# Two-layer mixture-of-experts kernel: routed experts' down projection as three float32r products per chunk, its weights split for every slot

**Trace summary.** How to read it: one execution, slowest core, us unless ns; L and a number is a source line. 1 busy time by engine, 2 the same in 40 slices (tenths; PEclk the granted TensorE clock), 3 DMA queues, 4 the chain that set the end, 5 groups by cost and what they waited for, 6 DMA issues and landing times.

```text
span 1153.3 us, 19047 instructions
## 1 busy us (share of the span) xinstructions
PE 1047.4 (91%) x5100; PEld 811.1 (70%) x5101; DVE 568.6 (49%) x1146; ACT 313.1 (27%) x596; POOL 351.4 (30%) x524
## 2 busy tenths in 40 slices
PE   7997979989999999999999999999799999999900
PEld 5676768767676666767667888888687887888700
DVE  5669833342222323222236554777556744666434
ACT  4412222243333333333333222333311111111100
POOL 0104120132222222222205542121333335767175
PEclk9998889989999999999999999999899999999955
DMA  9402153225333323333227885444644456999886
GB/s 324 170 19 92 64 182 128 101 74 207 103 102 98 109 91 109 100 100 103 97 92 233 268 277 180 128 140 135 214 152 146 152 159 221 315 330 316 262 271 226
DMA packets 96375, 189.95 MB, mean 165 GB/s; under 512 B 10232, under 2 KB 30712, under 8 KB 96200
## 3 DMA queue, kind: packets, MB, share of 16 engines
q1 hardware_dynamic: 69912, 104.65, 25.6%
q0 software_dynamic: 24400, 81.02, 23.8%
q10 hardware_dynamic: 2016, 3.67, 0.9%
HBM read 129.27 MB, written 60.03 MB: 164 GB/s over the span
## 4 chain that ended last, share of the span: by engine, by line
PE 82%; DVE 7%; DMA 4%; issue 2%; POOL 1%; ACT 1%; DVEq 0%; SPq 0%; POOLq 0%; ACTq 0%
PE ps_gu L973 31%; PE ps_o L973 23%; PE ps_o L1081 11%; PE ps_xT L892 5%; PE ps_hT L892 3%; PE ps_gu L892 2%; DMA fin_z<-ffn_slots,token_col 2%; PE ps_yT L892 2%; DVE r_hot_lo L1731 1%; DVE r_hot_hi L1732 1%; PE ps_r L1125 1%; POOL fin_z L736 1%; PE ps_yT L1125 1%; PE ps_o L921 1%; PE ps_yT L1156 1%
## 5 line engine op out<-in xcount | busy, mean ns | idle before, releaser
L973 PE MATMUL ps_o<-ffn_w,rows_T 128*128 x936 | 238.7, 404 | 2.5 <-DVE rows_T L1747 1.7
L973 PE MATMUL ps_gu<-gu_w,rows_T 128*128 x852 | 217.4, 404 | 0.1
L973 PEld LDWEIGHTS ps_o<-ffn_w,rows_T 128*128 128x128 f32 x936 | 171.5, 190 | 39.3 <-issue 3.8
L973 PEld LDWEIGHTS ps_gu<-gu_w,rows_T 128*128 128x128 f32 x852 | 155.9, 190 | 33.2 <-issue 1.0
L1747 DVE TENSOR_TENSOR rows_T<-ps_xT,rows_T 128x512 fp32r<-128x512 f32 x134 | 92.4, 689 | 161.9 <-ACT rows_T L1299 161.7
L973 PE MATMUL ps_gu<-sh_w,rows_T 128*128 128x512 f32 x576 | 149.7, 411 | 1.4 <-ACT rows_T L1299 1.4
L1081 PE MATMUL ps_o<-down_w,hid_T 128*128 x284 | 133.8, 594 | 1.1 <-ACT hid_T L1299 0.6
L743 POOL COPY slot_col<-idx 128x1 uint32 (+1 forms) x149 | 29.3, 197 | 343.5 <-PE ps_xT L892 298.0
L973 PEld LDWEIGHTS ps_gu<-sh_w,rows_T 128*128 128x128 f32 x576 | 108.4, 195 | 25.0 <-ACT rows_T L1299 1.9
L1299 ACT ACTIVATE rows_T<-ps_xT 128x512 fp32r<-128x512 f32 x134 | 80.6, 602 | 115.3 <-PE ps_xT L892 115.3
L973 PE MATMUL ps_o<-sh_w,s_hid_T 128*128 128x512 f32 x384 | 98.0, 401 | 1.1 <-ACT s_hid_T L1299 1.1
(11 more groups left out here) (178 smaller groups left out, 1250.6 us busy)
## 6 DMA issues: line engine op xcount, KB each, us to landing
ffn_slots<-res SPq DMA_DIRECT2D x78, 256.0 KB, 3.2
cond_slots<-res SPq DMA_DIRECT2D x71, 256.0 KB, 2.0
x_in<-in_x SPq DMA_DIRECT2D x8, 1024.0 KB, 7.8
we_raw<-in_L_ffn_We SPq DMA_DIRECT2D x32, 256.0 KB, 4.6
out<-fin_o SPq DMA_DIRECT2D x32, 256.0 KB, 4.1
p_rows<-res SPq DMA_DIRECT2D x16, 256.0 KB, 2.0
down_w<-in_L_cond_w_down POOLq DMA_DIRECT2D x4, 1024.0 KB, 6.4
c_p<-p_rows SPq DMA_DIRECT2D x16, 256.0 KB, 4.3
```

The costliest lines, as they stand in the source:

```text
L973: ins = pe.matmul(dst, lhs(l, c), rhs(r, c), start=n == 0, stop=n == len(steps) - 1)
```

**Timings so far.**

| what | value |
|---|---|
| time, median of 3 runs | 1153.33 us (1151.47 to 1156.86) |
| span of the profiled execution (its own time is the 1153.33 us run) | 1153.3 us |
| PE busy | 1047.4 us (91%) |
| PE weight loads busy | 811.1 us (70%) |
| DVE busy | 568.6 us (49%) |
| ACT busy | 313.1 us (27%) |
| chain that ended last, by engine | PE 82%, DVE 7%, DMA 4% |
| stage of the 71 slots | from about 240 to 607 us |

**Computes.**

```python
gp = _leaky(jnp.einsum('th,ehm->etm', x, w_gate))
up = jnp.einsum('th,ehm->etm', x, w_up)
y_all = jnp.einsum('etm,emh->eth', gp * up, w_down)        # the product that is changed
y_sel = y_all[topk_idx, jnp.arange(T)[:, None], :]
y = (y_sel * topk_w[..., None]).sum(1).reshape(b, s, h)
p = _leaky(hidden_states @ sw_gate) * (hidden_states @ sw_up) @ sw_down
y = y + p
...
y = jnp.einsum('bsd,eod->bseo', inputs, We) + be           # second mixture, inputs = y
return jnp.einsum('bseo,bse->bso', y, cw)                  # and x is added to it
```

**Patch.** The down product becomes three float32r matmuls per chunk, as the gate and up product is. ScalarE writes the high part of the transposed hidden values, VectorE the low part. The expert's down weights, resident in float32, are split for each slot into `down_hl`, 8 KB per partition with a single buffer: ScalarE copies the high part of a chunk once TensorE has used that chunk for the slot before, VectorE subtracts for the low part. `down_hl` lies where the raw shared down weights were loaded, so these are loaded after the last slot's down product, and split later. Room is made by packing the small tables (not shown), and `slot_tile` becomes the same tile as `lane`.

```diff
-        slot_tile = sb("slot_tile", [P, R_EVEN[0]], F32)
         lane = sb("lane", [P, P], F32)
+        slot_tile = lane
...
-        hid_T = sb("hid_T", [P, MC, P], F32)
+        hid_T = sb("hid_T", [P, 2, MC, P], F32R)
...
+        at(shared_at + 2 * KC * D * 4)
+        down_hl = sb("down_hl", [P, MC, 2, D], F32R)
+        until(work_at)
...
+        down_hi, DOWN_HI = iota_ready, 4
+        down_lo, DOWN_LO = iota_used, 4
+        down_used, DOWN_USED = small_turned, 1
+        hidT_lo, HIDT_LO = small_copied, 1
@@ sync
-            def load_shared():
-                for n, w in enumerate((sw_gate, sw_up, sw_down)):
+            def load_shared(parts=range(3)):
+                for n in parts:
+                    w = (sw_gate, sw_up, sw_down)[n]
...
             sp.wait_ge(gu_lo, E)
-            load_shared()
+            load_shared(range(2))
...
             sp.wait_ge(out_done[0], NS)
+            load_shared([2])
             for c in range(2):
                 load_p(c, c, first=True)
@@ tensor
+                    pe.wait_ge(hidT_lo, HIDT_LO + s)
                 turn(ps_hT, hid, MC).then_inc(hid_turned, 1)
...
             def down(s, b, first=False):
-                e = expert_of(0, s)
+
                 pe.wait_ge(hidT_done, s + 1)
+                pe.wait_ge(hidT_lo, HIDT_LO + s + 1)
                 if not first:
                     pe.wait_ge(res_ready[0], s - 1)
                 for c in range(MC):
-                    ins = pe.matmul(ps_o[b], hid_T[:, c, :],
-                                    down_w[:, bass.ds(e, 1), c, :].rearrange("p a n -> p (a n)"),
-                                    start=c == 0, stop=c == MC - 1)
+                    pe.wait_ge(down_hi, DOWN_HI + s * MC + c + 1)
+                    pe.wait_ge(down_lo, DOWN_LO + s * MC + c + 1)
+                    for n, (l, r) in enumerate(PASSES):
+                        ins = pe.matmul(ps_o[b], hid_T[:, l, c, :], down_hl[:, c, r, :],
+                                        start=c + n == 0, stop=c == MC - 1 and n == len(PASSES) - 1)
+                    if c < MC - 1:
+                        ins.then_inc(down_used, 1)
                 ins.then_inc(out_done[0], 1)
...
-                    pe.wait_ge(down_loaded, 16 * DOWN_LOADS)
...
-            pe.wait_ge(sw_lo, 6)
             pe.wait_ge(res_ready[0], NS)
             for t in range(1, OWN_LAG + 1):
+                if t == 2:
+                    pe.wait_ge(sw_lo, 6)
                 mid_step(HALF + t, t % 2, y_before(t), first=t == 1, down=t >= 2, own=False, first_down=t < 4)
@@ scalar
-                copy(hid_T[:, :, :].rearrange("p c n -> p (c n)"), ps_hT[:, 0:M]).then_inc(hidT_done, 1)
+                copy(hid_T[:, 0, :, :].rearrange("p c n -> p (c n)"), ps_hT[:, 0:M]).then_inc(hidT_done, 1)
+
+            def down_high(s, e, c, first=False):
+
+                if not first:
+                    if c < MC - 1:
+                        act.wait_ge(down_used, DOWN_USED + s)
+                    else:
+                        act.wait_ge(out_done[0], s)
+                copy(down_hl[:, c, 0, :],
+                     down_w[:, bass.ds(e, 1), c, :].rearrange("p a n -> p (a n)")).then_inc(down_hi, 1)
+
+            def results(s, b, first=False):
+
+                e = act.value_load(expert[0][0:1, bass.ds(s + 1, 1)], min_val=0, max_val=E - 1)
+                down_high(s + 1, e, 0)
+                result(s, b, first)
+                down_high(s + 1, e, 1)
...
-                result(s - 2, b)
+                results(s - 2, b)
...
+                if s == 1:
+                    act.wait_ge(gu_lo, E)
+                    act.wait_ge(down_loaded, 16 * DOWN_LOADS)
+                    e = act.value_load(expert[0][0:1, 0:1], min_val=0, max_val=E - 1)
+                    for c in range(MC):
+                        down_high(0, e, c, first=True)
...
-                result(s - 2, s % 2)
-            split_shared(1, [2])
+                if s < NS + 1:
+                    results(s - 2, s % 2)
+                else:
+                    result(s - 2, s % 2)
...
             s_leaks(sh[1], HALF)
+            split_shared(1, [2])
             for t in range(1, OWN_LAG + 1):
@@ vector
+            def hidden_T_lo(s):
+                dve.wait_ge(hidT_done, s + 1)
+                tt(hid_T[:, 1, :, :].rearrange("p c n -> p (c n)"), ps_hT[:, 0:M],
+                   hid_T[:, 0, :, :].rearrange("p c n -> p (c n)").bitcast(F32), ALU.subtract).then_inc(hidT_lo, 1)
+
+            def down_low(s):
+
+                e = dve.value_load(expert[0][0:1, bass.ds(s, 1)], min_val=0, max_val=E - 1)
+                for c in range(MC):
+                    dve.wait_ge(down_hi, DOWN_HI + s * MC + c + 1)
+                    tt(down_hl[:, c, 1, :], down_w[:, bass.ds(e, 1), c, :].rearrange("p a n -> p (a n)"),
+                       down_hl[:, c, 0, :].bitcast(F32), ALU.subtract).then_inc(down_lo, 1)
+
             def cond_step(s, b):
                 rows_lo(0, s + 1, 1 - b)
                 hidden(s, b)
+                hidden_T_lo(s - 1)
+                down_low(s - 1)
...
+                if s:
+                    hidden_T_lo(s - 1)
+                    down_low(s - 1)
             run(dve, cond_step, 2, NS - 1, 2)
             hidden(NS - 1, (NS - 1) % 2)
+            for s in (NS - 2, NS - 1):
+                hidden_T_lo(s)
+                down_low(s)
...
             s_rows_lo(HALF, 0)
             split_shared(1, [1])
             s_rows_lo(HALF + 1, 1)
+            s_hidden(sh[1], HALF)
             split_shared(1, [2])
-            s_hidden(sh[1], HALF)
```

More of the change, by code:

```diff
@@ L20 @@
+import math
 from contextlib import ExitStack
@@ L132, in moe_kernel, with three @@
         gate_T = sb("gate_T", [P, KC, E], F32)
[L133 to L137, removed]
+        def three(name, shape_of, dt, early, late):
+            made = {}
+            made[0] = sb(f"{name}0", shape_of(0), dt)
+            end = cursor[0]
+            at(end - mybir.dt.size(dt) * math.prod(shape_of(0)[1:]))
+            made[late] = sb(f"{name}{late}", shape_of(late), dt)
+            until(end)
+            at(end)
+            made[early] = sb(f"{name}{early}", shape_of(early), dt)
+            return [made[n] for n in range(3)]
+        idx = three("idx", lambda n: [P, R_EVEN[n]], U32, 2, 1)
+        pos = three("pos", lambda n: [P, TOP, R_TILES[n]], U32, 1, 2)
+        share = three("share", lambda n: [P, TOP, R_TILES[n]], F32, 1, 2)
+        expert = three("expert", lambda n: [P, R_EVEN[n]], I32, 2, 1)
+        cols = sb("cols", [P, 8], U32)
+        slot_col = cols[:, 0:4]
+        own_col = cols[:, 4:8].rearrange("p (b k) -> p b k", b=2)
         token_col = sb("token_col", [P, 4, TOP], U32)
-        own_col = sb("own_col", [P, 2, TOP], U32)
         rows = sb("rows", [P, 2, D], F32)
@@ L701, in _ @@
                                     base=0, pattern=[[1, P]], channel_multiplier=-1).then_inc(tables_made, 1)
-            for n, (table, step, lanes) in enumerate(((lane, 1, 0), (slot_tile, 1, 0), (tile_edge, P, 0),
+            for n, (table, step, lanes) in enumerate(((lane, 1, 0), (tile_edge, P, 0),
                                                       (token, P, 1), (rev8, -1, 0))):
@@ L1435, in _ @@
                     hidden_T(s - 1, first=s == 1)
+                if s == 1:
[4 more added lines that the diff above has]
+                        down_high(0, e, c, first=True)
                 if s >= 2:
                     act.wait_ge(p_stored[s % 2], all_turns(HALF, s % 2))
-                    result(s - 2, s % 2, first=True)
+                    results(s - 2, s % 2, first=True)
             run(act, cond_step, 4, NS - 1, 2)
@@ L1560, in _ @@
             copy = nc.vector.tensor_copy
-            for n, table in enumerate((lane, slot_tile, tile_edge, token, rev8)):
+            for n, table in enumerate((lane, tile_edge, token, rev8)):
                 dve.wait_ge(iota_ready, n + 1)
                 copy(table[:, :], iota_i[:, 0:table.shape[1]]).then_inc(iota_used, 1)
-            dve.wait_ge(iota_used, 5)
+            dve.wait_ge(iota_used, 4)
             dve.wait_ge(small_turned, 1)
```

**After the run.** New time over old: 0.9928, so faster.

The kernel with the change takes 1148.51 us (median of 9 runs, 1145.54 to 1152.77), beside 1156.24 us for the kernel before in the same 9 rounds (1151.47 to 1159.67). The ratio is 0.9928, 95% interval 0.9911 to 0.9946: by this ratio 8.3 us faster. The profiled execution took 1145.54 us, its span is 1143.5 us.

What follows compares the result with a forecast made beforehand. The prediction took TensorE to bound the kernel amid the slots, so a slot costs what its matmuls cost. 18 us saved in the slots less 4 us at the stage's end gave 14 us saved: 1139 us, range 1130 to 1151.

Steps and rivals of the forecast that it cites:

- 18 us from the slots: In the loop over slots: a cheaper down product saves 0.25 us per slot, 18 us over 71 slots.
- 4 us at the end of the stage: After the last slots: first shared product about 3 us later, late load of shared down weights perhaps 1 us.
- the added work lies off the path: Amid the slots: VectorE gets some 1.5 us and ScalarE 1.2 us more, both near 3.1 of 5 us.
- The faster product: Down product on TensorE: six float32r matmuls take 1.53 us against 1.72 or 1.88 us, losing 0.2 to 0.35 us.
- The cover: Behind each down product: transposes and gate and up hold TensorE 3.4 us, while the refill takes about 1.9 us.
- the last refills without cover: End of stage: no gate and up hides the refill; with VectorE's later shared split, first shared product about 3 us later.
- the late load of the shared down weights: End of the stage: loading these weights after the last slot's down product may cost 1 us.
- The case for slower: Amid the slots: refill over 3.4 us, TensorE stands 0.6 us, loss 0.35 us per slot, 1182 us; chance slower 0.07.

**Why the time fell by 8 us and not by 14.**

The forecast was 1139 us, 14 us saved from 1153.33 us: 18 us from the slots less 4 us at the end of the stage. Measured were 1148.51 us and, against the kernel before in the same rounds, 8.3 us (ratio 0.9928, interval 0.9911 to 0.9946). The direction was right, and so was the cheaper product. What failed is the step that the added work lies off the path: amid the slots the refill of the single weight buffer, with what TensorE's instruction stream has to do behind it, takes longer than TensorE's work, and that cost 8.4 us.

- **The faster product: right, and sized too low.** Each down product was taken to lose 0.25 us. Along the chain of waits it fell from 1.72 to 1.41 us, 0.31 us, or 21 us over 68 slots. With the refill moved forward, a slot took 4.86 us instead of 5.17 us and the whole 0.31 us came through. The estimate set unlike times side by side: the 3.05 us for twelve float32r matmuls hold the tail of the last one, the 1.72 us for the old product do not. From start to start the twelve take 2.80 us, so six take 1.40 us.
- **"The added work is off the path": this step failed, and it is the main cause of the small gain.** The prediction let the refill of the single weight buffer take 1.9 us behind the down product, against 3.4 us of cover. It took 3.2 us. The three operations that were counted (result copy, second high copy, second low subtraction) did take 1.93 us. Left out were the 1.26 us ahead of them: in ScalarE's order the copy of the turned hidden values, which waits for the whole down product, a load of the expert's number (0.34 us), and the first high copy stand there. The price was taken from the sizes of some of the operations and not from the order in which the engine meets its waits.
- **The cover was read from matmuls alone.** The low part came just in time for the down product's data. But TensorE's instruction stream stands until it has come, and then still has waits, a register load and in every second slot a loop branch to go through, 1.94 to 2.05 us, before the first weight load of the next gate and up product. From the start of a gate and up product to the refill's end pass 7.93 us, and with 2.04 us of instructions this is a circle of 9.97 us for two slots, while TensorE's work is 9.72 us. So slots took 4.99 us instead of 4.86 us: of the 21 us, 12.5 us were left, and 8.4 us were lost.
- **What shows it: the refill.** With the first high copy and its load of the expert's number moved ahead of the hidden copy, all 8.4 us came back in the slots, and the kernel took 1138.29 us, ratio 0.985 (0.982 to 0.988). With a refill of one column by the same instructions, which leaves the other columns of the weights unwritten after the first slot, the slots took 4.86 us too, so the number of instructions alone is not the cause. With the old product and the whole split work the slots stayed at 5.18 us. There TensorE's two slots take 10.34 us and the circle 10.26 us. The work of two slots holds two down products and the circle only one, so the faster product took 0.62 us from the one and 0.31 us from the other, and the circle became the longer.
- **What shows it: the instruction stream.** In a loop of six slots per turn a slot took 4.96 us. In the same loop, with the load of the expert's number moved ahead of the down product's waits in five of six slots and the refill as late as ever, it took 4.90 us. A single wait per chunk in place of two did not free the slots (4.97 us). The Trainium skill, in "Perfetto Trace Analysis" under Sequencer-only Instruction, says that the profiler shows only the execution of such an instruction and not its wait. The trace agrees: the wait for the low part is recorded for 0.05 us, 0.04 us after the part was written, and the stall itself appears nowhere but as "issue" on a later weight load.
- **The end of the stage: 4 us in sum, in part by luck.** The forecast was 3 us for the last refills without cover together with VectorE's later split of the shared weights, and 1 us for the late load of the shared down weights. Measured were 4.85 us up to the first shared product, and 0.84 us given back behind it, where TensorE stood 0.49 us instead of 1.09 us; the late load cost nothing that shows there. So one term was too small, another did not appear, and the sum of 4.0 us fits only because the two misses cancel. Both named reasons are there: the last down product stood 2.87 us for its refill, and the first shared product waited for VectorE, which split the shared weights behind the last low part. With the one-column refill 2.7 of the 4.85 us remained. Not foreseen was that the last down product took 2.90 us in place of 1.65 us at a lower granted clock. It ended at 601.0 us, before VectorE's 601.8 us, so this did not set the start of the shared product; with the split work and the old products, the clock at 1.00 throughout, the end cost 5.3 us.
- **The case for slower** put a refill of over 3.4 us and TensorE standing 0.6 us per slot. The refill came to 3.2 us, and the loss was 0.13 us per slot (4.99 less 4.86 us): the danger was named there, but the sum set it to zero.

**What to carry to other kernels.**

When a buffer with a single copy is refilled behind its use, follow the refill in the order of each engine's own waits, in the profile's timeline, and add what the waiting engine's instruction stream has to do afterwards; busy shares of about 60%, as ScalarE and VectorE had here, say nothing about it. Close the circle (gate and up product, use of the buffer, refill, instructions, and again) and compare it with the work of as many slots as it spans: a change that shortens the work can bring it below the circle, and then part of the gain is lost although no buffer is late for its data. In such a loop, start the part of the refill that is free first, and load register values ahead of the waits.

**What was not expected of the hardware.**

- A semaphore wait that rides on a queued weight load did not let TensorE's stream run ahead here: with that form of the wait the next control instruction came 0.05 or 0.06 us after the semaphore's event in 40 slots, and a slot took 4.97 us as with the separate wait. The Trainium skill, "Perfetto Trace Analysis" under Tensor Engine Instruction, has the sequencer ready for the next instruction once a matmul is pushed into its wait queue; with six queued instructions from the waiting weight load on (three weight loads, three matmuls) this trace shows it held, and the measurement decides.
- The granted clock fell at the stage's end, in the changed kernel and not in every kernel that waits there. Of the changed kernel's stretches around it (the third number from the end is the granted clock) the first has TensorE waiting for most of the time, the second has the last down product:

```profile
594.00:598.00 4.00, 1.16 (x5) 0.48 (x3) 1.28 (x3) 3.50 (x6) 0.00 (x0) 1.00 0.31 102
598.00:602.00 4.00, 2.98 (x7) 1.94 (x8) 3.73 (x4) 2.53 (x3) 0.00 (x0) 0.57 0.18 66
602.00:606.00 4.00, 4.00 (x20) 3.31 (x21) 2.57 (x2) 1.20 (x2) 1.66 (x4) 1.00 0.77 232
```

  So TensorE ran mostly at its lower level of 1.2 GHz in these 4 us (a mean of 0.57 of full speed), after it had worked only 1.16 of 4 us, and a down product of six matmuls took 2.90 us instead of 1.65 us. In the kernel before, with waits of at most 0.62 us at the same place, the granted clock stayed at 1.00. But it also stayed at 1.00 in the kernel with the split work and the old products, whose last down product waited just as long:

```profile
608.26 2.10 PE L1112 MATMUL ps_o<-down_hl,hid_T 128*128 128x512 f32 x4 [2.87 <-DVE down_hl L1870]
```

```profile
606.00:610.00 4.00, 1.74 (x4) 0.60 (x4) 2.59 (x4) 3.71 (x5) 0.00 (x0) 1.00 0.42 131
```

  So the wait of 2.87 us does not decide it alone, and the cause stays open. In four of the other kernels measured the low clock also lay on the first shared product, which then took 7.1 to 7.6 us instead of 5.9 us; in these four the way from there to the first combined rows took 14.2 to 14.7 us, against 12.9 us in the changed kernel.
